# Attention scores from two float32r parts in 48 rows, two heads on the two halves of TensorE's rows, instead of three bf16 parts in 96 rows

## The edit

The scores are now computed from two float32r parts (an upper part and the rest) instead of three bf16 parts. The stack of a head has 48 rows instead of 96: q as upper, lower, upper, and k as upper, upper, lower. Two heads lie on the two halves of TensorE's rows, partitions from 0 and from 64, and the two matmuls of a pair write different banks. The items of the maxima go by lane and pair, and the slots of the items in the steps are moved to fit. The negated maxima are two float32 parts in rows 48 and 49 of each half, loaded by two DMAs instead of one. A chunk of stacks is loaded by eight DMAs instead of six. In the projection phase the second cast and the third part fall away, a unit is stored by four DMAs instead of six, the parts are float32 in DRAM, and x and its normalized form lie in the buffer of the values instead of in the stacks.

```diff
@@ -52,15 +52,15 @@
         s.NU = 2 * s.SG
         s.GH = 4
         s.G = HEADS // s.GH
-        s.ROWS = 6 * s.HD
+        s.ROWS = 3 * s.HD
+        s.PAIRS = s.GH // 2
         s.ER = EXPERTS * RANK // P
 
 
 
 
-Q_RUNS = [(0, 3), (0, 2), (0, 1)]
-K_PARTS = [(0, 3), (1, 2), (2, 1)]
-STACK_LOADS = len(Q_RUNS) + len(K_PARTS)
+STACK_LOADS = 8
+LANE = 64
 MP = 2
 
 
@@ -91,31 +91,36 @@
 class Stacks:
 
 
+
+
     def __init__(s, nc, z, sb, sem):
         s.z = z
-        s.q = [sb(f"q_stack{n}", [P, z.NC, z.GH, z.CT], BF16) for n in range(2)]
-        s.k = [sb(f"k_stack{n}", [P, z.NC, z.GH, z.CT], BF16) for n in range(2)]
+        s.q = [sb(f"q_stack{n}", [P, z.NC, z.PAIRS, z.CT], F32R) for n in range(2)]
+        s.k = [sb(f"k_stack{n}", [P, z.NC, z.PAIRS, z.CT], F32R) for n in range(2)]
         s.s_loaded = [[sem(f"stack_loaded{n}_{qc}") for qc in range(z.NC)] for n in range(2)]
         s.s_qk = sem("scores_ready")
         s.s_ones = sem("k_stack_ones_ready")
-        s.parts = {n: nc.dram_tensor(f"{n}_parts", [z.NC * z.G, 3, 2, z.HALF, z.GH, z.CT], BF16,
+        s.parts = {n: nc.dram_tensor(f"{n}_parts", [z.NC * z.G, 2, 2, z.HALF, z.GH, z.CT], F32,
                                      kind="Internal").ap() for n in "qk"}
 
+    def set_ones(s, pool):
+        z = s.z
+        for n in range(2):
+            for lane in range(2):
+                wait(pool, s.s_ones, 2 * n + lane)
+                pool.memset(s.k[n][LANE * lane + 32:LANE * (lane + 1), :, :, :].bitcast(F32), 1.0).then_inc(s.s_ones, 1)
+
     def load(s, sp, g, tc):
 
         z, par = s.z, g % 2
-        own_q, own_k = (s.parts[n][g + tc * z.G].rearrange("s f e h t -> (s f e) (h t)") for n in "qk")
-        row = 0
-        for part, n in Q_RUNS:
-            sp.dma_start(s.q[par][row:row + z.HD * n, tc].rearrange("p h t -> p (h t)"),
-                         own_q[z.HD * part:z.HD * (part + n)]).then_inc(s.s_loaded[par][tc], DMA)
-            row += z.HD * n
-        row = 0
-        for part, times in K_PARTS:
-            src = own_k[z.HD * part:z.HD * (part + 1)].rearrange("(a p) t -> a p t", a=1)
-            sp.dma_start(s.k[par][row:row + z.HD * times, tc].rearrange("p h t -> p (h t)"),
-                         src.broadcast_to([times, z.HD, z.GH * z.CT])).then_inc(s.s_loaded[par][tc], DMA)
-            row += z.HD * times
+        done = s.s_loaded[par][tc]
+        for lane in range(2):
+            own_q, own_k = (s.parts[n][g + tc * z.G].rearrange("s f e (p z) t -> z (s f e) p t", z=2)[lane] for n in "qk")
+            q, k = (t[par][LANE * lane:LANE * lane + z.ROWS, tc].bitcast(F32) for t in (s.q, s.k))
+            sp.dma_start(q[0:2 * z.HD], own_q).then_inc(done, DMA)
+            sp.dma_start(q[2 * z.HD:], own_q[0:z.HD]).then_inc(done, DMA)
+            sp.dma_start(k[0:z.HD], own_k[0:z.HD]).then_inc(done, DMA)
+            sp.dma_start(k[z.HD:], own_k).then_inc(done, DMA)
 
     def loaded(s, eng, g, tc):
         eng.wait_ge(s.s_loaded[g % 2][tc], DMA * STACK_LOADS * (g // 2 + 1))
@@ -129,17 +134,17 @@
 
 
 
-    LEFT = 1
-
-    SLOTS = [0, 4, 7, 10, 12, 17, 21, 25, 29, 33, 36, 38, 40]
+    LEFT = 2
+
+    SLOTS = [0, 5, 9, 11, 13, 17, 22, 26, 30, 34, 36, 38, 42]
 
     def __init__(s, nc, z, c, stacks, sb, sem):
         s.z, s.c, s.stacks = z, c, stacks
         s.ROWS = MP * z.GH * z.TT
-        s.top = sb("row_max", [P, 2, z.NC, z.GH, z.TT], F32)
-        s.top2 = sb("row_max_early_keys", [P, 2, z.GH, z.TT], F32)
-        s.neg = sb("neg_parts", [P, z.NC, MP, z.GH, z.TT], BF16)
-        s.rows = [sb(f"neg_rows{n}", [s.ROWS, P], BF16) for n in range(z.NC)]
+        s.top = sb("row_max", [P, 2, z.NC, 2, z.PAIRS, z.TT], F32)
+        s.top2 = sb("row_max_early_keys", [P, 2, 2, z.PAIRS, z.TT], F32)
+        s.neg = sb("neg_parts", [P, z.NC, 2, MP, z.PAIRS, z.TT], F32)
+        s.rows = [sb(f"neg_rows{n}", [s.ROWS, P], F32R) for n in range(z.NC)]
         s.s_item = sem("max_bank_filled")
         s.s_taken = sem("max_bank_read")
         s.s_comb = sem("max_combined")
@@ -186,21 +192,22 @@
             if kind == "turn":
 
                 pe.wait_ge(s.s_neg, MP * (z.NC * g + what + 1))
-                pe.transpose(bank[0:s.ROWS, 0:P // 2].bitcast(BF16), s.neg[:, what].rearrange("p s h t -> p (s h t)"),
-                             s.c["ident_b"][:, :]).then_inc(s.s_item, 1)
+                pe.matmul(bank[0:s.ROWS, 0:P], s.neg[:, what].rearrange("p z s h t -> p (z s h t)"), s.c["ident"][:, :],
+                          start=True, stop=True).then_inc(s.s_item, 1)
                 continue
-            qc, qt, kc, width, h0, heads = what
+            qc, qt, kc, width, lane, pair, heads = what
+            rows = slice(LANE * lane, LANE * lane + z.ROWS)
             for j in range(heads):
-                mm = pe.matmul(bank[:, j * width:(j + 1) * width], s.stacks.q[par][0:z.ROWS, qc, h0 + j, qt * P:(qt + 1) * P],
-                               s.stacks.k[par][0:z.ROWS, kc, h0 + j, 0:width],
+                mm = pe.matmul(bank[:, j * width:(j + 1) * width], s.stacks.q[par][rows, qc, pair + j, qt * P:(qt + 1) * P],
+                               s.stacks.k[par][rows, kc, pair + j, 0:width],
                                start=(j == 0), stop=True, skip_group_check=True)
             mm.then_inc(s.s_item, 1)
 
     def negate(s, dve, g, qc):
         base = MP * (s.z.NC * g + qc)
-        m = s.top[:, g % 2, qc].rearrange("p h t -> p (h t)")
-        part = [s.neg[:, qc, n].rearrange("p h t -> p (h t)") for n in range(MP)]
-        dve.tensor_scalar(part[0], m, -1.0, None, ALU.mult).then_inc(s.s_neg, 1)
+        m = s.top[:, g % 2, qc].rearrange("p z h t -> p z (h t)")
+        part = [s.neg[:, qc, :, n].rearrange("p z h t -> p z (h t)") for n in range(MP)]
+        dve.tensor_scalar(part[0].bitcast(F32R), m, -1.0, None, ALU.mult).then_inc(s.s_neg, 1)
         dve.wait_ge(s.s_neg, base + 1)
         dve.scalar_tensor_tensor(out=part[1], in0=m, scalar=-1.0, in1=part[0],
                                  op0=ALU.mult, op1=ALU.subtract).then_inc(s.s_neg, 1)
...
@@ -232,15 +239,19 @@
             if k == s.last_tile[g, qc]:
                 dve.wait_ge(s.s_taken, k + 1)
                 if qc > 0:
-                    m = s.top[:, par, qc].rearrange("p h t -> p (h t)")
-                    dve.tensor_tensor(m, m, s.top2[:, par].rearrange("p h t -> p (h t)"), ALU.max).then_inc(s.s_comb, 1)
+                    m = s.top[:, par, qc].rearrange("p z h t -> p (z h t)")
+                    dve.tensor_tensor(m, m, s.top2[:, par].rearrange("p z h t -> p (z h t)"), ALU.max).then_inc(s.s_comb, 1)
                     dve.wait_ge(s.s_comb, g + 1)
                 s.negate(dve, g, qc)
 
     def load_rows(s, act, g, qc):
 
         act.wait_ge(s.s_taken, s.turn_at[g, qc] + 1)
-        act.dma_start(s.stacks.q[g % 2][s.z.ROWS:s.z.ROWS + MP, qc], s.rows[qc][:, :]).then_inc(s.s_rows[qc], DMA)
+        half = s.ROWS // 2
+        for lane in range(2):
+            at = LANE * lane + s.z.ROWS
+            act.dma_start(s.stacks.q[g % 2][at:at + MP, qc].bitcast(F32),
+                          s.rows[qc][half * lane:half * (lane + 1), :].bitcast(F32)).then_inc(s.s_rows[qc], DMA)
 
 
 class Values:
@@ -258,6 +269,10 @@
         to = s.group[g % 2][:, chunk * z.TT:(chunk + 1) * z.TT, :, 0:z.HD]
         pool.tensor_copy(to.rearrange("p t h f -> p (t h) f"),
                          s.all[:, chunk, g].rearrange("p t (h f) -> p (t h) f", f=z.HD)).then_inc(s.s_group, 1)
+
+    def scratch(s):
+
+        return [s.all[:, n].rearrange("p g t f -> p (g t f)").rearrange("p (t d) -> p t d", t=s.z.TT) for n in range(2)]
 
     def residual(s):
 
...
@@ -464,12 +479,11 @@
             return ctx.enter_context(nc.semaphore(name))
 
 
-        xin = stacks.q[0][:, :, :, :].rearrange("p c h t -> p (c h t)").bitcast(F32).rearrange("p (t d) -> p t d", t=z.TT)
-        xn = stacks.k[0][:, :, :, :].rearrange("p c h t -> p (c h t)").bitcast(F32).rearrange("p (t d) -> p t d", t=z.TT)
+        xin, xn = values.scratch()
         wraw = [sb(f"w_in{k}", [P, 3 * z.D], F32) for k in range(z.DC)]
 
-        parts = [sb(f"parts{n}", [P, 3, 2, z.CT], BF16) for n in range(2)]
-        parts.append(wraw[1][:, :].bitcast(BF16).rearrange("p (n e t) -> p n e t", n=3, e=2))
+        parts = [[sb(f"parts{n}_{half}", [P, 2, z.CT], F32R)[:, :, :] for half in ("hi", "lo")] for n in range(2)]
+        parts.append([wraw[n][:, 0:2 * z.CT].bitcast(F32R).rearrange("p (e t) -> p e t", e=2) for n in range(2)])
         whi = sb("whi", [P, z.DC, 3 * z.D], F32R)
         wlo = sb("wlo", [P, z.DC, 3 * z.D], F32R)
         xhi = sb("xhi", [P, z.NC, z.DC, z.CT], F32R)
...
@@ -546,19 +556,18 @@
                 n, u = NU * i + p, ORDER[i][p]
                 to = stacks.parts["qk"[u // z.SG]]
                 g = i * z.G + u % z.SG * z.GH
-                for part, ready in enumerate((s_p1, s_p2, s_p3)):
+                for part, ready in enumerate((s_p1, s_p2)):
```

(94 more changed lines are left out.)

## The program it belongs to

```python
x = hidden_states                                  # (2, 1024, 512)
h = layernorm(x)
q, k, v = h @ wq, h @ wk, h @ wv                   # 32 heads of 16
q = q * cos + rotate_half(q) * sin                 # k in the same way
scores = einsum('bhqd,bhkd->bhqk', q, k) / sqrt(16)
scores = where(causal, scores, finfo.min)
attn = softmax(scores, axis=-1)
x = x + einsum('bhqk,bhkd->bhqd', attn, v) @ wo
# then a layer norm, a linear layer with a low-rank update whose experts
# are weighted by a softmax over the mean token, and the residual
```

## The kernel as it stood

| | |
|---|---|
| median of 3 runs | 486.79 us (486.79 to 489.69) |
| span of the profiled execution, slowest core | 489.3 us (cores from 469.3 to 489.3) |
| granted TensorE clock, mean of a core | 0.850 to 0.891 of full speed |
| busy TensorE, matmul | 383.1 us (78%) |
| busy VectorE | 306.0 us (63%) |
| busy ScalarE | 212.8 us (43%) |
| busy GpSimd | 133.3 us (27%) |
| TensorE idle ahead of the attention's scores, ended by the landing of k_stack | 38.6 us in 10 waits |
| TensorE idle in the projection phase, ended by the landing of k_stack | 18.0 and 8.8 us |
| DMA packets, bytes | 21491, 38.78 MB |
| attention phase, first to last score matmul | 143.9 to 438.5 us |

### Profiler output for the unedited kernel

How to read it: one execution, slowest core, us unless ns; L and a number is a source line. 1 busy time by engine, 2 the same in 40 slices (tenths; PEclk the granted TensorE clock), 3 DMA queues, 4 the chain that set the end, 5 groups by cost and what they waited for, 6 DMA issues and landing times. The chain is left out here.

```text
span 489.3 us, 6279 instructions; the slowest of 8 cores (469.3 to 489.3 us)
## 1 busy us (share of the span) xinstructions
PE 383.1 (78%) x2114; PEld 186.3 (38%) x2114; DVE 306.0 (63%) x877; ACT 212.8 (43%) x338; POOL 133.3 (27%) x141
## 2 busy tenths in 40 slices
PE   0979875531969975994996899698698599999986
PEld 0758753420633321331232233233133122336875
DVE  4499543250859964883686488498378467445862
ACT  1443320220125742664454456475266256752561
POOL 1976862083002121035024023414122102220000
PEclk9979995875977987897599589799579669999979
DMA  8801242224210392233024124124113200160001
GB/s 222 292 23 40 94 110 86 94 73 122 86 50 1 63 268 84 54 64 99 25 66 120 34 58 111 51 63 111 47 37 83 87 16 24 68 195 1 0 1 43
DMA packets 21491, 38.78 MB, mean 79 GB/s; under 512 B 4564, under 2 KB 11220, under 8 KB 21460
## 3 DMA queue, kind: packets, MB, share of 16 engines
q1 hardware_dynamic: 20916, 38.25, 27.4%
q10 hardware_dynamic: 544, 0.13, 0.1%
HBM read 27.64 MB, written 10.60 MB: 78 GB/s over the span
## 5 line engine op out<-in xcount | busy, mean ns | idle before, releaser
L1009 ACT ACTIVATE probs<-bank_pair 128x1024 f32<-128x1024 f32 (+1 forms) x192 | 149.0, 810 | 132.8 <-PE bank_pair L1065 130.7
L1065 PE MATMUL bank_pair<-q_stack,k_stack 98*128 98x512 bf16 (+3 forms) x384 | 109.5, 374 | 44.2 <-DMA k_stack<-k_parts 38.6
L228 DVE CUSTOM_DVE_ANT_0 bank<-bank,causal 128x512 f32<-128x512 f32 (+3 forms) x225 | 104.8, 520 | 27.9 <-PE bank L194 27.7
L222 DVE TENSOR_REDUCE row_max_early_keys<-bank 128x1 f32<-128x512 f32 x112 | 71.5, 682 | 54.7 <-PE bank L194 54.7
L194 PE MATMUL bank<-k_stack,q_stack 96*128 96x512 bf16 (+3 forms) x337 | 102.1, 379 | 1.0 <-DVE row_max L228 0.2
L975 POOL TENSOR_SCALAR_AFFINE_SELECT probs<-probs 128x512 f32<-128x512 f32 x64 | 43.0, 671 | 209.2 <-ACT probs L1009 209.2
L1082 PE MATMUL bank<-probs,v_group 128*32 128x512 f32 (+3 forms) x768 | 88.4, 536 | 3.5 <-ACT out_raw L936 3.5
L1065 PEld LDWEIGHTS bank_pair<-q_stack,k_stack 98*128 98x128 bf16 x384 | 33.9, 105 | 99.3 <-DMA k_stack<-k_parts 46.8
L194 PEld LDWEIGHTS bank<-k_stack,q_stack 96*128 96x128 bf16 x337 | 35.1, 110 | 63.1 <-DVE row_max L228 21.7
L228 DVE DVE_READ_ACCUMULATOR2_ANT row_max<- 128x1 f32 x256 | 35.9, 140 | 0.0
L1082 PEld LDWEIGHTS bank<-probs,v_group 128*32 128x32 f32 x768 | 16.1, 113 | 38.9 <-issue 20.6
(11 more groups left out here) (187 smaller groups left out, 506.9 us busy)
## 6 DMA issues: line engine op xcount, KB each, us to landing
out_by_group<-out_raw SPq DMA_DIRECT2D x7, 512.0 KB, 9.2
w_in<-in_w_in SPq DMA_DIRECT2D x12, 256.0 KB, 8.4
q_parts<-parts SPq DMA_DIRECT2D x24, 128.0 KB
q_stack<-q_parts SPq DMA_DIRECT2D x16, 192.0 KB
k_stack<-k_parts SPq DMA_DIRECT2D x16, 192.0 KB
q_stack<-in_x SPq DMA_DIRECT2D x8, 256.0 KB, 7.7
q_stack<-q_parts SPq DMA_DIRECT2D x16, 128.0 KB
k_stack<-k_parts SPq DMA_DIRECT2D x16, 128.0 KB
```

The lines of the kernel that those rows point to most:

```text
L222: dve.reduce_max(to, bank[:, 0:heads * width].rearrange("p (h k) -> p h k", h=heads), AX.X).then_inc(s.s_taken, 1)
L228: ins = dve.tensor_tensor_reduce(out=scores, in0=scores, in1=s.c["causal"][:, z.CT - width:], scale=1.0, scalar=-3e38, op0=ALU.add, op1=AL ...
L1009: act.activation(probs[step % RING][:, 2 * pair:2 * pair + 2, 0:w], st[pair][:, :, 0:w], ACT.Exp, scale=z.HD ** -0.5).then_inc(s_exp, 1)
L1065: mm = pe.matmul(st[pair][:, h % 2, 0:z.CT - q0(step)], ks[g % 2][0:z.ROWS + MP, kb // z.TT, h, kb % z.TT * P:(kb % z.TT + 1) * P], qs[g % ...
```

## Expected

It took TensorE to bound the attention outside stack waits, with VectorE's maxima as the floor beneath; 487 us less 31 us in the attention and 12 us in the projection phase gave 444 us, range 424 to 470 us.

## Timing with the edit

Run time went up by 6.8%.

The changed kernel takes 521.74 us (median of five runs, 517.36 to 528.54) against 486.79 us: 1.068 times the time of before, with a 95% interval of 1.061 to 1.076. It was forecast at 444 us; it is 35 us slower.

A forecast was written before the change was run, and what follows sets the result against it.

The forecast's parts named there:

- The step that failed: the clock was taken as given: Attention score matmuls: side by side, they and the maxima's columns lose up to half of about 15 us per group at full clock.
- The rival that it named: Halves don't overlap or float32r pays, stack loads land later: attention loses 30 us, projection gains 12, 505 us; slower had 0.05.
- Side by side: Attention score matmuls: pairs on two halves of the rows overlap, saving up to half of about 15 us per group.
- float32r as free as bf16: Score and maxima matmuls: the sum held no charge for float32r; its weight loads and 128-column matmuls appeared only in the rival.
- VectorE's floor: Attention: VectorE's maxima, some 30 us per group, with turns and waits between banks put a floor near 33 us; 34 expected.
- The forecast of 31 us less for the attention: Attention: groups fall from 38.1 to 34 us, 28 us over seven, plus 3 us in the last group.
- Longer stalls for the stacks: Attention stack loads: same bytes in shorter pieces, more DMAs; TensorE waits longer than the earlier 5.2 and 6.6 us.
- The projection phase: Unit stores shrink from 8.2 to about 5.5 us, saving 8 us; missing cast and third part save 4: 12 us.

## Looking back

### Why the prediction was wrong

**The main cause of the 35 us.** The changed kernel's attention phase runs at the lower level of TensorE's clock most of the time: granted 0.59 in the middle of the phase where the kernel before had 0.87 (both on the same core). TensorE becomes the bound again, a full step takes 4.58 us at 1.2 GHz against about 2.7 us before at 2.4 GHz, and the phase lasts 310 us instead of 281. That the time goes where the clock is low is shown by the changed kernel with the attention's score matmuls issued twice, 384 matmuls that compute nothing new: the clock came back to 0.94 and it took 491.0 us instead of 521.7.

Two things that the change does bring the clock down. The first is the rows: the change cuts a head from 96 rows to 48. With nothing done to the kernel before but to cut its score matmuls from 96 to 98 rows to 48, with the same columns, count and loads (it leaves out the products of the other parts and the maximum in the exponent), the clock fell to 0.50 on every core and the time rose from 492.7 to 595.8 us; with 66 rows it was 546.9 us. The second is float32r. The changed kernel has its 48 to 50 rows on both halves side by side, and with TensorE reading only the upper 16 bits of the same elements, as bf16, this layout took 471.9 us at a clock of 0.74 to 0.85, 13 us less than the kernel before on that chip. So the halved rows alone, side by side and in bf16, would not have made it slower than before; read as float32r they took another 50 us.

**Busy is not enough.** With 48 rows TensorE was busy for 200.00 of 200 us, and the granted clock was 0.50 all the same; with the doubled matmuls 0.59 became 0.94, and TensorE was no busier than without them (187.3 of 200 us against 189.5). The page "TensorE: Matmul & The Clock Gate" of the Trainium skill, section "What's actually happening", says that the throttled clock is the default and that activity releases it. By that rule the doubled matmuls had to help, and the trace agrees.

**The step that failed: the clock was taken as given.** The prediction costed the halves at full clock and took the lower clock only as something that would make the gain larger ("more where the clock is halved"). It never asked whether the clock itself hangs on what the change takes away. That term was put at nothing and was the largest one. The rival that it named, halves that don't overlap or float32r that pays for its loads, gave 505 us. Its halves did overlap and its stack loads did not come later; float32r did pay for its loads, but the larger cost, the clock, was not in it.

**Side by side: right.** The forecast was that two heads on the two halves of the rows overlap. They do: at the lower clock the group behind a pair starts 0.59 or 0.42 us later, not 0.85. With the order changed so that heads of one half come back to back, the changed kernel took 571.7 us, 50 us more. Two heads side by side also put the rows of both halves in use at the same time, and the clock was 0.59 against 0.54 for back to back. The gain shows where TensorE is the bound: at the lower clock a full step takes 4.58 us, and in the kernel before with its score matmuls cut to 48 rows, one head after the other, 5.28 us. At the upper clock it does not: a full step of the changed kernel on one of its two faster cores takes 2.95 us, with a wait of 0.31 us for VectorE in it, against 2.7 to 2.8 us before.

**float32r as free as bf16: wrong.** The prediction charged nothing for the type in its sum. With TensorE reading only the upper 16 bits of the same elements as bf16, and all else unchanged, the kernel took 471.9 us, 50 us less and 13 us below the kernel before on that chip. Part of it is direct: at the same lower clock the first pair of a step costs 0.18 us more and the last banks for the maxima as much, 4.58 against 4.22 us for the step. These are the places where TensorE changes between score and value matmuls, and the two weight loads of the first pair take 0.29 us there in float32r and 0.10 us in bf16. That makes, as an estimate from the two steps, 0.36 us for each of 96 steps, four fifths of them at the lower clock: some 28 us of the 57 us by which the attention phases differ (310 against 253 us). The rest goes with the clock, 0.59 against 0.77 on the same core: with the clock held at 0.94 by the doubled matmuls, the float32r kernel's attention took 265 us, only 12 us more than the 253 us of the bf16 reading, in spite of the added work. Why float32r costs clock, by the gaps of its loads or by itself, no run separates. The page "TensorE: Matmul & The Clock Gate" of the Trainium skill, section "Weight-path perf modes — Fast Weight Load (FWL) and DoubleRow", says that the fast weight load has nothing to give to fp32; the 0.29 and 0.10 us above agree in direction, though the bf16 reading was strided and no run took the load by itself.

**VectorE's floor: about right.** The prediction put a group at no less than about 33 us and expected 34. With the clock back by the doubled matmuls, a group of the changed kernel took 31.8 us, and at the lower clock 41.0 us. The forecast of 31 us less for the attention means 250 us; read as bf16 it took 253 us. The forecast gain was there to be had, and the clock and float32r took it.

**Longer stalls for the stacks: wrong, in the change's favour.** The prediction had the loads land later and the stalls grow. Before, TensorE waited 38.6 us for them in the attention phase; after, not at all, and in the bf16 reading, the fastest kernel of the layout, 3.0 us at most on any core. The kernel before with its score matmuls stopped after half of the columns waited 44.6 us, so it was not only that the steps became longer. The DMA rows of the kernel before show what was slow in the old loads. Columns: length, busy us (instructions) of TensorE's matmuls, its weight loads, VectorE, ScalarE and GpSimd, then the granted clock, the DMA share and GB/s; the stack DMAs were issued from 177.7 us on, and TensorE stood still for the last 5.2 us before 192.5 us:

```profile
185.00:187.00 2.00, 2.00 (x22) 0.54 (x14) 1.16 (x5) 0.72 (x2) 0.77 (x2) 1.00 0.73 290
187.00:193.00 6.00, 0.81 (x6) 0.22 (x3) 1.14 (x4) 0.00 (x0) 1.19 (x3) 0.70 0.13 54
```

For the last six microseconds the sixteen engines are 13% busy, as much as two of them, at 54 GB/s: a tail, not a lack of bandwidth. The page "DMA: Bandwidth & Descriptors" of the Trainium skill, section "Rules for kernel authors", says that a leading zero-stride broadcast of fewer than 16 copies confines a DMA to at most that many engines. The old k loads broadcast a part three times and two times in just that form, and the new ones have no broadcast; the tail fits the rule, but no run changed the broadcast alone.

**The projection phase: the sign was wrong.** The prediction had a store of a unit shrink from 8.2 to 5.5 us because it has four DMAs instead of six, and 12 us fall away in all. The store takes 10.2 us (10.0 to 10.4 by core). That is nearer to its bytes than to its number of DMAs: two float32 parts are 8 bytes for an element where three bf16 parts were 6, 4/3 as many, and 10.18 is 1.24 times 8.20. The attention starts 7 us later, not 12 us earlier, though a cast and a subtraction were saved. The wait for the load ends only some 2 us later than before (at 123.0 instead of 120.7 us, medians of the cores), so most of the 7 us arise behind it, and no run says by what. So 19 us of the 78 us by which the forecast missed lie here, and the rest in the attention.

### What to carry to other kernels

Before rows of the array are given up, whether to save precision parts or to pack heads, ask what that does to the granted clock: here the same matmuls got 0.50 of the clock with 48 rows, without a single gap, and 0.87 with 96. When a change makes TensorE's work smaller and the kernel slower, put harmless matmuls back as a test; if the time falls, the clock is the cause. Don't cost a store by its number of DMAs alone when its bytes change, and read the share of busy DMA engines over time to see whether a slow load is full or is a tail on a few engines.

### What the runs showed of the hardware that was not expected

The granted clock fell with the rows in use, at a higher busy time of TensorE. In the kernel before it was 0.82 to 0.90 with 96 rows, 0.58 to 0.76 with 66 rows and 0.50 with 48 rows, and the times were 485.1 to 492.7, 546.9 and 595.8 us in that order. And useless matmuls pay: 384 more of them made the changed kernel 31 us faster, at a clock of 0.94 instead of 0.59, while doubling those of the maxima as well cost 21 us again, with the clock at 0.94 to 1.00.
